# The first scores of a decoder layer: norm, query product and stacks by token halves, key stacks in two groups, GpSimd moved behind the first split

## Chip, cores and metric

The kernel runs on the 8 cores of one Trainium2 chip. Each core takes one of the eight batch rows (512 tokens of 256 features) through the whole layer, and no core needs another. The metric is the device time of the slowest core in microseconds (us). The engines are named as the profile names them: PE (TensorE matmul), PEld (its weight load), DVE (VectorE), ACT (ScalarE), POOL (GpSimd) and SP (SyncE, which only issues DMAs here).

## What is computed

```python
x = norm(x + linear_attention(x))            # elu+1 features, 16 heads of 16
x = norm(x + cross_attention(x, ctx, ctx))   # below
x = norm(x + moe_ffn(x))                     # top 2 of 4 experts, low-rank deltas on one FFN

def cross_attention(query, key, value):
    q, k, v = split_heads(query @ Wq.T + bq), split_heads(key @ Wk.T + bk), split_heads(value @ Wv.T + bv)
    attn = softmax(q k^T / sqrt(16))         # 16 heads, 512 x 512
    return (attn v) @ Wo.T + bo
```

The change lies at the seam between the first and the second line: from the end of the linear attention to the first softmax scores of the cross attention.

## The kernel before

Every engine has its program written out by hand, in order, and engines meet only at semaphores (`wait_ge`, `then_inc`); nothing reorders an engine's own list. The program order of each engine is therefore the schedule.

At the seam, these steps follow each other:

1. The linear attention ends with `attT` (attention output, transposed), and PE forms its output projection `w_o` in two halves of two token tiles (L1083). DVE adds the residual, takes the norm's statistics (`ln_stats(0, ...)`, by halves h = 0, 1), POOL raises the variance to -1/2 (`rsqrt_var`, L449) and forms `shift` = -mean x rstd. `ln_apply` then normalises the four token tiles of `x1`: the even ones on DVE, the odd ones on ACT.
2. PE projects V from the context (L1086), transposes the four tiles of `x1` (L1094), and when ACT and DVE have copied both feature chunks of `x1T`, multiplies by `w_q2` for the first feature chunk, 512 tokens at once (L1102).
3. Queries and keys are each split into three bf16 parts (high, middle, low). A score is then one matmul over 96 rows, six 16-row terms: `QS` holds the query terms, `KS` the key terms, one slot per head. The keys are split early, and SP moves them into `KS` by 12 DMAs of 128 KB: `stack_K(part, ...)` for each part, in each part for both groups of eight heads (`a` = 0, 1; L377), all on one semaphore `KS_in`. For the queries of the first four heads PE does the same with selection matrices, `pick_part` into four PSUM banks (L1106), and ACT copies each bank into `QS` (`pick_copy`). The other heads' queries go by DMA (`stack_Q`).
4. `max_scores(n)` (L1133): 64 tiles of 128 queries x 512 keys, four heads x four token tiles for each of four groups. DVE takes each row's negative maximum, `row_max` (L812), from a ring of three PSUM banks. After every eight tiles (two heads) the maxima are split into three bf16 parts; the first and the last such split run on DVE (`split_max`, L825 to L834), the others on POOL. PE transposes the parts (`max_rows`, L1143), ACT copies them into `QS` as three more rows (`rows_copy`), and only then can `scores(p)` (L1160) and the exponentials (L645) of those heads start. Twelve tiles (`MAX_LEAD`) run ahead of the first `scores`.
5. From there on 32 pairs of scores, exponentials and later `values` follow in one long, interleaved loop, and after it the output projection, the second norm and the FFN.

POOL's list at this place is: the residual bias on `x`, the low parts of the keys, the two norm halves, a triangle mask, a wait for all of `KS_in`, two memsets (`stack`, `selrho`), the bias add for `x1b` (used only after the cross attention), and the split of the second query chunk (L495 to L499). `keep_warm` puts matmuls on PE whose output is not used.

## Time and profile before

| What | Value |
|---|---|
| Median of 3 runs | 160.1 us (159.78 to 161.25) |
| The profiled execution's own time | 158.65 us |
| Its span, slowest core (7) | 156.9 us; all cores 155.2 to 156.9 us |
| Mean granted PE clock of the cores | 0.962 to 0.981 |
| Busy over the span (core 7) | PE 87%, DVE 64%, ACT 45%, POOL 40% |

The span runs from the first to the last instruction of the core; the execution's own time is 1.75 us longer. All times inside the kernel below are us from the start of core 7's span. "Idle before" in a row is the time the engine stood still ahead of that instruction, with what ended it.

### The profile page before, as it was taken

Reading aid. Unit: us, or ns where it says so; the run is one execution under the profiler, and the core shown is the slowest. Engines: PE = TensorE matmul, PEld = TensorE weight load, DVE = VectorE, ACT = ScalarE, POOL = GpSimd, SP = SyncE. Lnnn points to the kernel's source line nnn. Section 1 sums busy time; section 2 is a strip of 40 time slices with the busy share of each in tenths; the row PEclk is TensorE's granted clock in tenths of the full one; section 3 lists DMA queues with packets and bytes.
Section 4 is the critical chain, followed back from the end, with each engine's and each line's share of the span. In section 5 each row is a group of like instructions: output and inputs, shape, how many; then the busy total and the mean of one; then the engine's idle time right before and its main releaser. Section 6 shows DMA issues by size and latency. Waiting matters only on the chain.

```text
span 156.9 us, 2145 instructions; the slowest of 8 cores (155.2 to 156.9 us)
## 1 busy us (share of the span) xinstructions
PE 136.7 (87%) x748; PEld 70.5 (45%) x748; DVE 100.7 (64%) x227; ACT 71.4 (45%) x101; POOL 62.0 (40%) x100
## 2 busy tenths in 40 slices
PE   6799999996395999999989989989997998999900
PEld 2134566862140333333223322422655983699900
DVE  2006666856179789868768785358283575999881
ACT  3018305231331266775877787684307105764011
POOL 6899910740097010214466060000025300799331
PEclk9999999999999599999999999999999999999996
DMA  4899100699932325920000000000000000000003
GB/s 131 205 314 299 32 0 4 130 111 114 112 36 76 110 59 143 330 74 0 0 2 4 0 0 0 0 4 0 0 0 0 6 0 0 0 0 4 0 0 134
DMA packets 8008, 9.55 MB, mean 61 GB/s; under 512 B 2045, under 2 KB 5885, under 8 KB 7998
## 3 DMA queue, kind: packets, MB, share of 16 engines
q1 hardware_dynamic: 7294, 8.57, 24.4%
q10 hardware_dynamic: 704, 0.86, 1.9%
q8 instruction: 6, 0.10, 0.2%
q14 instruction: 4, 0.03, 0.1%
HBM read 5.94 MB, written 0.52 MB: 41 GB/s over the span
## 4 chain that ended last, share of the span: by engine, by line
PE 60%; DVE 12%; DMA 9%; ACT 8%; SPq 5%; issue 2%; POOL 1%; ACTq 0%; POOLq 0%; DVEq 0%
PE ps L1170 10%; PE ps L1287 7%; PE ps L1160 7%; PE ps L1309 6%; PE ps L1133 6%; DMA KS<-k_part 6%; SPq L377 5%; DVE nm L812 4%; ACT QS L573 4%; DMA w_dq<-in_attn_Wdq 4%; PE ps L1017 3%; PE ps L1011 3%; PE ps L1143 3%; PE ps L1046 2%; DVE stats L707 2%
## 5 line engine op out<-in xcount | busy, mean ns | idle before, releaser
L812 DVE TENSOR_REDUCE nm<-ps 128x1 f32<-128x512 f32 x64 | 41.0, 686 | 14.6 <-PE ps L1133 14.6
L645 ACT ACTIVATE prob<-ps 128x1024 f32<-128x1024 f32 x32 | 31.9, 1023 | 11.0 <-PE ps L1160 10.9
L1133 PE MATMUL ps<-KS,QS 96*128 96x512 bf16 x64 | 22.9, 390 | 2.5 <-DMA KS<-k_part 2.4
L1160 PE MATMUL ps<-QS,KS 99*128 99x512 bf16 x64 | 19.3, 389 | 0.7 <-ACT QS L573 0.2
L1170 PE MATMUL ps<-prob,V 128*32 128x512 f32 x128 | 16.8, 604 | 1.6 <-ACT O L573 1.1
L544 POOL TENSOR_TENSOR hid_part<-prob,hid_part 128x512 fp32r<-128x512 f32 x7 | 11.9, 1736 | 11.5 <-ACT hid_part L573 11.5
L449 POOL TENSOR_TENSOR rstd<-vareps,half 128x2 f32<-128x2 f32 x6 | 4.5, 748 | 29.9 <-DVE vareps L713 29.9
L573 ACT ACTIVATE QS<-ps 3x1024 bf16<-3x1024 bf16 (+1 forms) x11 | 9.3, 862 | 14.4 <-PE ps L1143 9.6
L1133 PEld LDWEIGHTS ps<-KS,QS 96*128 96x128 bf16 x64 | 6.3, 99 | 20.2 <-DVE nm L812 11.8
L1032 PE MATMUL ps<-warm 128*128 128x512 bf16 x42 | 14.1, 438 | 1.2 <-DVE warm L700 1.2
L1309 PE MATMUL ps<-w_out_part,hid_part 128*128 128x256 f32 x96 | 12.5, 289 | 0.0
L1287 PE MATMUL ps<-x2T_part,w_i_part 128*128 128x256 f32 (+1 forms) x72 | 12.5, 327 | 0.0
L1309 PEld LDWEIGHTS ps<-w_out_part,hid_part 128*128 128x128 f32 x96 | 12.0, 189 | 0.3
L513 POOL CAST nm_part<-nm 128x8 bf16<-128x8 f32 x6 | 1.1, 190 | 27.0 <-DVE nm L812 27.0
L1287 PEld LDWEIGHTS ps<-x2T_part,w_i_part 128*128 128x128 f32 x72 | 10.2, 190 | 1.2 <-issue 0.2
L736 DVE SCALAR_TENSOR_TENSOR qT<-qexp,qT 128x512 f32<-128x512 f32 x2 | 1.4, 693 | 12.6 <-ACT qexp L578 12.6
L1160 PEld LDWEIGHTS ps<-QS,KS 99*128 99x128 bf16 x64 | 5.3, 99 | 8.9 <-ACT QS L573 3.1
L569 ACT ACTIVATE x<-x,shift,rstd 128x256 f32<-128x256 f32 x4 | 2.4, 599 | 13.3 <-POOL shift L453 13.3
L985 DVE TENSOR_TENSOR prob<-prob,O 128x512 f32<-128x512 f32 x8 | 7.8, 970 | 0.3
L1143 PE MATMUL ps<-identb,nm_part 128*3 128x128 bf16 x64 | 5.0, 223 | 2.4 <-DVE nm_part L834 2.3
L1032 PEld LDWEIGHTS ps<-warm 128*128 128x128 bf16 x42 | 4.4, 107 | 6.0 <-issue 2.1
L439 POOL MEMSET KS<- 3x8192 bf16 x1 | 6.9, 6919 | 0.1
(183 smaller groups left out, 212.3 us busy)
## 6 DMA issues: line engine op xcount, KB each, us to landing
KS<-k_part SPq DMA_DIRECT2D x12, 128.0 KB, 5.8
QS<-q_part SPq DMA_DIRECT2D x18, 64.0 KB, 2.6
w_i<-in_ffn_WiT SPq DMA_DIRECT2D x1, 1024.0 KB, 6.8
w_out<-in_ffn_WoT SPq DMA_DIRECT2D x1, 1024.0 KB, 10.9
xT<-in_xT SPq DMA_DIRECT2D x2, 256.0 KB, 4.2
ctxT<-in_ctxT ACTq DMA_DIRECT2D x1, 512.0 KB, 10.0
x<-in_x SPq DMA_DIRECT2D x1, 512.0 KB, 11.0
out<-x SPq DMA_DIRECT2D x2, 256.0 KB, 2.2
```

Of the source, the lines that this page charges most:

```text
L377: sp.dma_start(KS[t * DH:(t + 1) * DH, a * HL:(a + 1) * HL, :], k_part[part][a * P // 2:(a + 1) * P // 2, :, :]).then_inc(KS_in, 16)
L544: nc.gpsimd.tensor_tensor(hid_part[1][:, f % HID, :], hid[:, f, :], hid_part[0][:, f % HID, :].bitcast(F32), ALU.subtract).then_inc(hid_lo, 1)
L573: return nc.scalar.activation(dst, src, ACT.Copy)
L645: nc.scalar.activation(prob[:, u % PROBS, 2 * i:2 * i + 2, :], ps[:, SC[p % 2]:SC[p % 2] + 2, :], ACT.Exp, scale=SCALE).then_inc(exp_done, 1)
L812: nc.vector.reduce_max(nm[:, g % 2, t, j:j + 1], ps[:, RING_BANK["max", n], :], AX_X, negate=True)\
L1032: nc.tensor.matmul(ps[:, bank, :], warm[:, 0:P], warm[:, :], start=True, stop=True)
L1133: nc.tensor.matmul(ps[:, bank, :], QS[0:ROWS, slot(g, j), chunk(t)], KS[0:ROWS, slot(g, j), :], start=True, stop=True).then_inc(mx_done, 1)
L1143: last = nc.tensor.transpose(ps[ROWS:MROWS, bank, :].bitcast(BF16)[:, a * T + t * P:a * T + (t + 1) * P], nm_part[:, g % 2, t, :, 2 * i + ...
L1160: last = nc.tensor.matmul(ps[:, SC[p % 2] + a, :], KS[0:MROWS, head, chunk(kt)], QS[0:MROWS, head, :], start=True, stop=True)
L1170: last = nc.tensor.matmul(ps[32 * j:32 * j + 32, OB, :], V[:, kt, GH * g + j, :], prob[:, u % PROBS, j, :], start=(kt == 0), stop=(kt == K ...
L1287: nc.tensor.matmul(ps[:, f % Z, ts], w_i_part[w][:, c * F + f * P:c * F + (f + 1) * P], x2T_part[a][:, c, ts], start=(n == 0 and c == 0 an ...
L1309: last = nc.tensor.matmul(ps[:, Z + j // 2, (j % 2) * D:(j % 2 + 1) * D], hid_part[a][:, f % HID, chunk(j)], w_out_part[w][:, f * D:(f + 1 ...
```

## The change

- **Linear attention's end.** The key-value context of each feature chunk gets its own PSUM bank and its own mask step (`ctx_mask(c)`), `q_sum(1)` stands between them on DVE, and the attention product runs chunk by chunk. The first half of the key projection moves from ahead of that product to behind it.
- **Loads.** `ctxT` is issued by SP, fourth in its list, and no longer by ACT.
- **Norm and query product by token halves.** `x1` tiles 0 and 1 are normalised on ACT, 2 and 3 on DVE. PE transposes and projects tokens 0 to 255 first (`project_Q(0)`), then tokens 256 to 511; the split of the first query chunk and the `pick` matmuls of the first two heads follow the halves. The V projection is cut by token tile and put between these steps.
- **First maxima.** `tile_at` orders the first tiles as two heads x two token tiles of the first half, then of the second half.
- **Key stacks.** SP sends all six DMAs of heads 0 to 7 first, then the other six, on two semaphores; the first tile waits for the first group alone.
- **POOL.** The `x1b` add moves ahead of the key-stack wait, behind the end of the first query chunk's split; the second chunk's split waits for the end of the first `split_max`.

The diff, cut to its core:

```diff
             load(w_u[:, :], d["attn_Wu"], w_u_in)
+            load(ctxT[:, :, :], c_v, ctxT_in)
...
-            act.dma_start(ctxT[:, :, :], c_v).then_inc(ctxT_in, 16)
...
-            stack_K(0, khi_ready)
-            stack_K(1, kmid_ready)
-            stack_K(2, klo_ready)
-            stack_Q(0, 0, qhi_ready, 1)
...
+            sp.wait_ge(khi_ready, C)
+            stack_K(0, 0)
+            sp.wait_ge(kmid_ready, C)
+            stack_K(1, 0)
+            sp.wait_ge(klo_ready, C)
+            stack_K(2, 0)
+            for part in range(NSPLIT):
+                stack_K(part, 1)
+            stack_Q(0, 0, qhi_ready, 2)
...
+            rsqrt_var(0, 0)
+            pool.wait_ge(ve_ready[0], 2)
+            nc.gpsimd.tensor_tensor(rstd[0][:, 2:4], vareps[0][:, 2:4], half[:, 2:4], ALU.pow).then_inc(rstd_ready[0], 1)
...
-            pool.wait_ge(KS_in, 16 * 2 * NTERM)
+            pool.wait_ge(x1_act, 2)
+            pool.wait_ge(x1_dve, 2)
+            pool.wait_ge(qlo_ready, 2)
+            add_bias(x1b, x1, bo2_row, x1b_ready)
+            for a in range(2):
+                pool.wait_ge(KS_in[a], 16 * NTERM)
             step(nc.gpsimd.memset(stack[:, :, :, :], 0.0))
...
-            pool.wait_ge(qhi_ready, C)
+            pool.wait_ge(nm_split, 1)
+            pool.wait_ge(qhi_ready, 3)
...
+            def ctx_mask(c):
+                dve.wait_ge(ctx_done, c + 1)
+                bank = CTX_BANK[c]
+                nc.vector.tensor_tensor(ctxbd[:, c, 0:P], ps[:, bank, 0:P], blockmask[:, :], ALU.mult)
+                nc.vector.tensor_scalar(ctxbd[:, c, P:P + HL], blockmask[:, 0:P:DH], ps[:, bank, P:P + 1], None,
+                                        ALU.mult).then_inc(ctx_ready, 1)
...
-            copy(x1T[:, 0, :], ps[:, 6, :]).then_inc(x1T_act, 1)
+            copy(x1T[:, :, tokens(0)], ps[:, X1T_BANK[0], :].rearrange("p (c t) -> p c t", c=C)).then_inc(x1T_act, 1)
+            act.wait_ge(x1T_done, 2)
+            copy(x1T[:, 0, tokens(1)], ps[:, X1T_BANK[1], tokens(0)]).then_inc(x1T_act, 1)
...
-            Q_high(0, 0)
-            for j in range(GH):
-                pick_copy(j)
-            Q_high(1, OB)
+            for h in range(2):
+                Q_high(0, h, tokens(h), h + 1)
+            for m in range(GH):
+                pick_copy(m)
+            Q_high(1, OB, slice(0, T), 3)
...
             pe.wait_ge(w_v2_in, 16)
-            for h in range(2):
-                project_rows(3 + h, ctxT, w_v2, h, V_done)
...
+            for kt in range(KT - 1):
+                if kt == 2:
+                    pe.wait_ge(res_1, 2)
+                project_V(kt)
+            for j in range(NT // 2):
+                pe.wait_ge(x1_act, j + 1)
+                x1_columns(j, ((X1T_BANK[0], 0), (X1T_BANK[0], T // 2)))
+            project_V(KT - 1)
...
+            project_Q(0)
+            pe.wait_ge(kr_ready, C)
+            for j in range(NT // 2, NT):
+                pe.wait_ge(x1_dve, j - 1)
+                x1_columns(j, ((X1T_BANK[1], 0), (X1T_BANK[2], 0)))
+            keep_warm(MX[0], 2)
...
+            project_Q(1)
...
+            def pick_halves(h, part):
...
+                for j in range(GH // 2):
+                    last = nc.tensor.matmul(ps[0:ROWS, PICK_BANK[h], tokens(j)], pick[part][:, j, :],
+                                            q_part[part][:, 0, tokens(h)], start=(part == 0 and j == 0),
+                                            stop=(part == NSPLIT - 1), skip_group_check=True)
...
-                    pe.wait_ge(KS_in, 16 * 2 * NTERM)
-                if g == 0 and t == 0:
-                    pe.wait_ge(pick_ready, j + 1)
+                    pe.wait_ge(KS_in[0], 16 * NTERM)
+                if n in PICK_READY:
+                    pe.wait_ge(pick_ready, PICK_READY[n])
                 if n == GH * NT:
+                    pe.wait_ge(KS_in[1], 16 * NTERM)
                     pe.wait_ge(QS_in[0], 16 * NTERM)
...
+            max_scores(9)
+            project_half(OB, w_q2, x1T, chunk(1), 1, Q_done)
+            keep_warm(SC[1], 3)
+            max_rows(0)
```

On PE, from the V projection (`w_v`) over the transposes of `x1` and the query product (`xT,w_q`) to the first maxima tile (`KS,QS`), the kernel before has:

```order
L1025 MATMUL ps<-w_v,ctxT 128x256 x8
L1094 MATMUL ps<-ident,x 128x128 x8
L1032 MATMUL ps<-warm 128x512 x4
L1011 MATMUL ps<-xT,w_q 128x512 x2
L1106 MATMUL ps<-q_part,pick 96x512 x9
L1133 MATMUL ps<-KS,QS 128x512
```

The first tile comes behind one transposition block, one 512-token query product and the picking of three whole heads. The same stretch of PE now:

```order
L1112 MATMUL ps<-w_v,ctxT 128x256 x6
L1119 MATMUL ps<-ident,x 128x128 x4
L1112 MATMUL ps<-w_v,ctxT 128x256 x2
L1126 MATMUL ps<-xT,w_q 128x256 x2
L1119 MATMUL ps<-ident,x 128x128 x4
L1057 MATMUL ps<-warm 128x512 x2
L1126 MATMUL ps<-xT,w_q 128x256 x2
L1057 MATMUL ps<-warm 128x512 x2
L1155 MATMUL ps<-q_part,pick 96x256 x8
L1190 MATMUL ps<-KS,QS 128x512
```

Transposes and query product stand twice, at half the width, with a quarter of the V projection between the first pair, and eight half-width picks of two heads are all that stands ahead of the first tile.

On DVE, between the norm's last step (`x<-x,mv,rstd`) and the first eight maxima, the kernel before has:

```order
L722 TENSOR_SCALAR x<-x,mv,rstd 128x256 x2
L803 COPY xT<-ps 128x512
L782 TENSOR_TENSOR V<-ps,rows 128x16x16 x4
L847 SCALAR_TENSOR_TENSOR qexp<-ps,cols,q_part 128x512
L850 CAST q_part<-qexp 128x512
L852 TENSOR_TENSOR q_part<-qexp,q_part 128x512
L812 TENSOR_REDUCE nm<-ps 128x1 x8
```

and now:

```order
L802 TENSOR_TENSOR V<-ps,rows 128x16x16 x2
L823 TENSOR_SCALAR x<-x,mv,rstd 128x256 x2
L802 TENSOR_TENSOR V<-ps,rows 128x16x16
L827 COPY xT<-ps 128x256
L802 TENSOR_TENSOR V<-ps,rows 128x16x16
L872 SCALAR_TENSOR_TENSOR qexp<-ps,cols,q_part 128x256
L875 CAST q_part<-qexp 128x256
L877 TENSOR_TENSOR q_part<-qexp,q_part 128x256
L872 SCALAR_TENSOR_TENSOR qexp<-ps,cols,q_part 128x256
L875 CAST q_part<-qexp 128x256
L877 TENSOR_TENSOR q_part<-qexp,q_part 128x256
L835 TENSOR_REDUCE nm<-ps 128x1 x8
```

Two of the four V bias adds have moved ahead of the norm's last step, and the query split stands twice at half the width.

On POOL, from the triangle mask to the second split of maxima, with what each instruction waits for, before:

```order
L479 AFFINE_SELECT tri<-tri 128x64 [waits setup_pool]
L482 MEMSET stack 128x800 [waits KS_in,setup_pool]
L483 MEMSET selrho 96x128 [waits setup_pool]
L484 MEMSET selrho 3x128
L443 TENSOR_TENSOR x1b<-x,rows 128x256 [waits ln_odd0,ln_even0,setup_pool]
L443 TENSOR_TENSOR x1b<-x,rows 128x256 x3
L495 TENSOR_TENSOR qexp<-qT,q_part 128x512 [waits q2_ready,qhi_ready]
L497 CAST q_part<-qexp 128x512 [waits qr_pool]
L499 TENSOR_TENSOR q_part<-qexp,q_part 128x512 [waits qmid_pool]
L513 CAST nm_part<-nm 128x4x2 [waits mx_free]
```

and now:

```order
L491 AFFINE_SELECT tri<-tri 128x64 [waits setup_pool]
L454 TENSOR_TENSOR x1b<-x,rows 128x256 [waits x1_dve,qlo_ready,x1_act,setup_pool]
L454 TENSOR_TENSOR x1b<-x,rows 128x256 x3
L499 MEMSET stack 128x800 [waits KS_in1,KS_in0]
L500 MEMSET selrho 96x128 [waits setup_pool]
L501 MEMSET selrho 3x128
L508 TENSOR_TENSOR qexp<-qT,q_part 128x512 [waits qhi_ready,q2_ready,nm_split,setup_pool]
L510 CAST q_part<-qexp 128x512 [waits qr_pool]
L512 TENSOR_TENSOR q_part<-qexp,q_part 128x512 [waits qmid_pool]
L526 CAST nm_part<-nm 128x4x2 [waits mx_free]
```

The bias add has passed the memsets, the memsets keep their wait for all key stacks, and the query split has the end of DVE's first split as one more wait.

## Rows read from the trace of the kernel before

**Rows 1.** Chain that ended last, 18 to 56 us: start, duration, what.

```profile
20.22 2.12 PE ps L1066 x16
...
26.54 0.65 SPq L377
...
34.35 8.65 DMA KS<-k_part
...
54.38 0.83 PE ps L1160 x2
```

**Rows 2.** Timeline 22 to 62 us, query side: start, busy, engine, line, operation [idle before].

```profile
37.11 0.69 ACT L614 ACTIVATE q_part<-ps,cols 128x512 bf16<-128x512 f32 x1 [2.30 <-PE ps L1011]
...
40.28 1.56 ACT L573 ACTIVATE QS<-ps 96x512 bf16<-96x512 f32 x3 [2.48 <-PE ps L1106]
...
43.05 0.39 PE L1133 MATMUL ps<-KS,QS 96*128 96x512 bf16 x1 [2.37 <-DMA KS<-k_part]
```

**Rows 3.** The key stacks' DMAs, line 377: ns min/median/max to issue; us to landing.

```profile
L377 SPq DMA_DIRECT2D KS<-k_part x12: 578/585/1427, 26.5 to 34.3; - x12
...
DMA to landing us min/median/max: 3.5/5.8/8.7
```

**Rows 4.** Timeline 22 to 62 us: the first maxima, their split and their rows.

```profile
45.42 3.78 DVE L812 TENSOR_REDUCE nm<-ps 128x1 f32<-128x512 f32 x6 [0.39 <-PE ps L1133]
...
49.81 1.17 POOL L499 TENSOR_TENSOR q_part<-qexp,q_part 128x512 bf16<-128x512 f32 x1
...
49.99 1.01 DVE L831 CAST nm_part<-nm 128x8 bf16<-128x8 f32 x1
...
52.17 1.02 ACT L573 ACTIVATE QS<-ps 3x1024 bf16<-3x1024 bf16 x1 [4.41 <-PE ps L1143]
...
55.46 6.67 DVE L812 TENSOR_REDUCE nm<-ps 128x1 f32<-128x512 f32 x11 [0.78 <-PE ps L1133]
```

**Rows 5.** The casts of DVE's two splits (49 and 98 us): ns min/median/max.

```profile
L825 DVE CAST nm_part<-nm x2: 176/350/524, 49.2 to 97.9; 128x8 bf16<-128x8 f32 x2
L831 DVE CAST nm_part<-nm x2: 172/591/1010, 50.0 to 98.3; 128x8 bf16<-128x8 f32 x2
```

**Rows 6.** Stretches: busy of PE, PEld, DVE, ACT, POOL; PE clock, DMA share, GB/s.

```profile
40.00:43.00 3.00, 0.68 (x3) 0.12 (x1) 0.00 (x0) 1.56 (x3) 0.00 (x0) 1.00 1.11 110
...
47.00:51.00 4.00, 2.05 (x8) 0.37 (x6) 3.90 (x7) 0.76 (x2) 3.15 (x4) 1.00 0.24 75
51.00:55.00 4.00, 3.65 (x15) 1.56 (x16) 2.75 (x6) 1.02 (x1) 0.00 (x0) 0.58 0.35 108
...
64.00:68.00 4.00, 4.00 (x28) 1.55 (x27) 3.08 (x5) 2.49 (x3) 0.00 (x0) 1.00 0.87 302
```

**Rows 7.** Timeline 22 to 62 us: output projection and norm.

```profile
25.76 3.69 PE L1025 MATMUL ps<-w_o,attT 128*128 128x256 f32 x16
...
31.02 0.60 ACT L569 ACTIVATE x<-x,shift,rstd 128x256 f32<-128x256 f32 x1 [3.06 <-POOL shift L453]
...
31.81 0.86 POOL L449 TENSOR_TENSOR rstd<-vareps,half 128x2 f32<-128x2 f32 x1 [0.82 <-DVE vareps L713]
```

**Rows 8.** Groups by shape, 0 to 60 us: busy us, mean ns | idle before.

```profile
L727 DVE COPY kv<-ps 128x256 f32<-128x256 f32 x4 | 1.7, 422 | 0.0
...
L482 POOL MEMSET stack<- 128x800 bf16 x1 | 0.8, 764 | 9.4 <-DMA KS<-k_part 9.4
```

**Rows 9.** Timeline of POOL from 57 us: its splits of maxima.

```profile
58.01 0.19 POOL L513 CAST nm_part<-nm 128x8 bf16<-128x8 f32 x1 [7.04 <-DVE nm L812]
...
69.67 0.19 POOL L513 CAST nm_part<-nm 128x8 bf16<-128x8 f32 x1 [5.82 <-DVE nm L812]
```

**Rows 10.** Timeline of SP, 26 to 60 us.

```profile
37.83 16.76 SPq L385 DMA_DIRECT2D QS<-q_part  x18
...
58.46 0.50 SPq L353 DMA_DIRECT2D w_i<-in_ffn_WiT  x1
```

**Rows 11.** The page's DMA issues: KB each, us from issue to landing.

```profile
ctxT<-in_ctxT ACTq DMA_DIRECT2D x1, 512.0 KB, 10.0
```

More of the change, by code:

```diff
@@ L61 @@
 COLUMNS_AFTER = 28
-Q1_AFTER = (1, 3)
 PROBS = 6
@@ L226, in decoder_layer @@
         w_q2_in = sem("w_q2_in")
-        KS_in = sem("KS_in")
+        KS_in = [sem(f"KS_in{a}") for a in range(2)]
         QS_in = [sem(f"QS_in{c}") for c in range(C)]
@@ L255, in decoder_layer @@
         shift_ready = [sem(f"shift_ready{i}") for i in range(3)]
-        ln_even = [sem(f"ln_even{i}") for i in range(3)]
-        ln_odd = [sem(f"ln_odd{i}") for i in range(3)]
+        ln_even = {2: sem("ln_even2")}
+        ln_odd = {2: sem("ln_odd2")}
+        x1_act, x1_dve = sem("x1_act"), sem("x1_dve")
         x1T_done, x1T_act, x1T_dve, x1b_ready = sem("x1T_done"), sem("x1T_act"), sem("x1T_dve"), sem("x1b_ready")
@@ L1097, in _, with project_V, x1_columns @@
-            keep_warm(SC[1], 4)
+            def project_V(kt):
+                for c in range(C):
+                    last = nc.tensor.matmul(ps[:, V_BANK[kt // 2], kt % 2 * D:(kt % 2 + 1) * D], ctxT[:, c, chunk(kt)],
+                                            w_v2[:, c, :], start=(c == 0), stop=(c == C - 1))
+                last.then_inc(V_done, 1)
+            def x1_columns(j, at):
+                for c in range(C):
+                    bank, first = at[c]
+                    last = nc.tensor.transpose(ps[:, bank, first + j % 2 * P:first + (j % 2 + 1) * P], x1[:, j, chunk(c)],
+                                               ident[:, :])
+                if j % 2:
+                    last.then_inc(x1T_done, 1)
@@ new lines, in project_Q @@
+            def project_Q(h):
+                for c in range(C):
+                    last = nc.tensor.matmul(ps[:, h, tokens(0)], w_q2[:, c, chunk(0)], x1T[:, c, tokens(h)],
+                                            start=(c == 0), stop=(c == C - 1))
+                last.then_inc(Q_done, 1)
+            pe.wait_ge(w_v2_in, 16)
+            for kt in range(KT - 1):
+                if kt == 2:
+                    pe.wait_ge(res_1, 2)
+                project_V(kt)
+            for j in range(NT // 2):
+                pe.wait_ge(x1_act, j + 1)
+                x1_columns(j, ((X1T_BANK[0], 0), (X1T_BANK[0], T // 2)))
@@ L1098, in _ @@
+            project_V(KT - 1)
             pe.wait_ge(x1T_act, 1)
-            pe.wait_ge(x1T_dve, 1)
             pe.wait_ge(w_q2_in, 16)
             pe.wait_ge(kr_ready, 1)
-            project(0, w_q2, x1T, chunk(0), Q_done)
-            def pick_part(j, part):
-                ins = nc.tensor.matmul(ps[0:ROWS, PICK_BANK[j], :], pick[part][:, j, :], q_part[part][:, 0, :],
-                                       start=(part == 0), stop=(part == NSPLIT - 1))
-                if part == NSPLIT - 1:
-                    ins.then_inc(picked, 1)
+            project_Q(0)
@@ new lines, in _ @@
+            pe.wait_ge(kr_ready, C)
+            for j in range(NT // 2, NT):
+                pe.wait_ge(x1_dve, j - 1)
+                x1_columns(j, ((X1T_BANK[1], 0), (X1T_BANK[2], 0)))
+            keep_warm(MX[0], 2)
+            pe.wait_ge(x1T_act, 2)
+            pe.wait_ge(x1T_dve, 1)
+            project_Q(1)
[4 more added lines that the diff above has]
+                                            stop=(part == NSPLIT - 1), skip_group_check=True)
+                if part == NSPLIT - 1:
+                    last.then_inc(picked, 1)
@@ L1112, in _, with pick_head @@
+            def pick_head(j):
+                for part in range(NSPLIT):
+                    last = nc.tensor.matmul(ps[0:ROWS, PICK_BANK[j], :], pick[part][:, j, :], q_part[part][:, 0, :],
+                                            start=(part == 0), stop=(part == NSPLIT - 1))
+                last.then_inc(picked, 1)
             taken = []
```

185 lines of the change are left out of this document (91 added, 94 removed).

## Prediction

> **What bounds the kernel now.** The table's busy shares say PE, but they are averages, so I read the chain that ended last next. From 55 us to the end it is mostly PE work. Ahead of that stands one long detour: from 26.54 us it runs through SP's twelve key-stack issues and an 8.65 us landing to the first maxima tile at 43.05 us [rows 1], where PE has idled 2.37 us on that DMA [rows 2]. Second, what would be late without it: the query side. ACT's first pick copy starts at 40.28 us and takes about 0.58 [rows 2], so PE could have begun the first tile at about 40.95 us; the key stacks alone cost 2.1 us. Third, what follows the first tile: DVE needs 0.63 us per tile (six in 3.78) [rows 4], eight of them, then the four-step split, which takes 2.0 us here (49.23 to 51.22) because its casts stretch: the second lasts 1.01 us, from 49.99 to 51.00, while a POOL instruction runs from 49.81 to 50.98 [rows 4]. The same casts take 0.17 to 0.18 us at 98 us, where POOL is still [rows 5]. Fourth, PE itself: it is busy 2.05 of 4 us from 47 to 51 us, and from 51 to 55 us its granted clock averages 0.58 [rows 6], that is mostly the 1.2 GHz level. So the transposed maxima and the first `scores` (54.38 us) [rows 1] come late and slow. From the thirteenth tile, at 55.46 us [rows 4], one fixed loop follows. I therefore predict where that thirteenth tile lands and carry the shift to the end.
>
> **The change part by part.**
>
> *End of the attention.* Before, the eight products of L1066 start at 20.22 us [rows 1], behind all four mask steps. Now the first chunk's four start as soon as PE has finished the second context chunk, about 18.9 us, and the last four wait for the second mask until about 20.0. But the half key projection that filled PE's gap comes behind them, 0.86 us of PE work, so the transposes start only about 0.2 us earlier. Bounds: 0 to 0.9 us. I take 0.2; everything below starts with it, from the output projection at 25.76 [rows 7] on.
>
> *Loads.* `ctxT` landed 10.0 us after its issue [rows 11], at 12.2 us, and PE touches it at 18.9 before and 21 now. SP's later loads move back by one issue, half a microsecond, and share the same bytes. All were there many microseconds early: nothing, unless one lands 5 us later.
>
> *Norm and query product by halves.* The first `shift` reaches ACT 0.2 us before its 31.02 [rows 7]; two applies end at about 31.9 (the second half a microsecond behind the first). PE fills the wait with three quarters of V, transposes tiles 0 and 1 by 32.4, and ACT copies both chunks by 33.0. Sixteen fp32 pieces of this width took 3.69 us [rows 7], 0.22 each, so `project_Q(0)` ends at 34.25, where before the whole product ended at 37.1 [rows 2]. ACT is in order: it must first take the second half's columns, which PE transposes at 34.0 to 34.65 (the rstd of 31.81 + 0.86 - 0.2 [rows 7] has long let DVE make those tiles), so the first half's high part is ready at 35.4, not 34.7. DVE has one V add in front and then three half-width steps of about 0.42 [rows 8] or less: low part at 36.7. PE meanwhile ends `project_Q(1)` at 36.4, picks the first half of two heads by 37.5, ACT copies it by 38.1. First tile: 38.2 us, if the keys are there.
>
> *Key stacks.* The twelve landings grow from 3.5 to 8.7 us behind their issues, with the median at 5.8 [rows 3], while the DMA engines are full at 110 GB/s [rows 6]: they are served in turn. The sixth issue is at about 30 us now as before, so the sixth lands at about 35.9. It needs to be there at 38.2: 2.3 us to spare, the wait is gone. The other six land at 42.8 as before; the first tile that reads them, tile 16, comes at about 50.5. They now stand behind the wait for the low key parts (29.2), which ends before SP gets there.
>
> *First maxima.* DVE starts at 38.6. PE has picks and a quarter of a microsecond of late query product between the tiles, so I add 0.25 us to eight times 0.63: the last maximum ends at 43.9 us (49.2 before).
>
> *Split, and POOL held back.* POOL's three query-split instructions now wait for the split, so it takes 0.8 us: 44.7 (51.22 before, so 1.2 us of the gain is this). Its memsets still wait for all key stacks, at 42.8: `stack` 0.76 us [rows 8] and two short ones, to about 44.2, beside the split's start. If they held up the casts as the query split did, the split could end up to 0.8 us later; I take 0.1. The Trainium skill's page "SBUF — State Buffer", section "Who interferes with whom", has VectorE casts and GpSimd share one port pair that the first holds for its whole instruction. The 1.01 us cast agrees; by that rule the memsets count too and the sum would be 153.3 instead of 152.6.
>
> *Rows and scores.* PE first ends the second half of the late query product and three warm matmuls (45.1), transposes the maxima in 0.6, and ACT, which has that query chunk's two passes in front (1.35 us, to 46.0), copies the rows by 47.0, against 53.2 [rows 4]. PE stands still 0.8 us there, not 2.3, so I expect the full clock: first `scores` at 47.1, the thirteenth tile on DVE at 47.95. Before 55.46: **7.5 us**.
>
> *What the new waits hold up.* POOL: behind its wait for the split are the second query chunk (46.0 to 49.1) and then the split of tiles 8 to 15. That one began at 58.01 [rows 9] when tile 15 was done, so 50.5 now: 1.4 us to spare. SP: the second chunk's stacks, issued until 54.6 [rows 10], end at about 52.7 and land by 55.5; the first tile that reads them, tile 32, comes after the split at 69.67 [rows 9], so after 62. The FFN weights, issued at 58.46 [rows 10], leave only about 2.4 us earlier, and POOL first wants them behind that same split; level, and with 3.8 us of idle POOL behind. `x1b` is wanted near the end. ACT's wait for the second columns is priced above.
>
> *Sum.* 158.65 us for the profiled execution less 7.5 is 151.15. The median of the runs is 1.45 above that execution, so **152.6 us**.
>
> **Rivals.**
>
> *The key stacks still bind.* If DMAs of one queue overlap, the first six land with the last, at 42.8. Then the first tile is at 42.9, eight maxima run without a gap to 48.4, and the thirteenth tile is at 51.9: 3.5 us gained, 156.6 us. For it: six transfers in a row now read the same 64 partitions. Against it: the landings of 3.5, 5.8 and 8.7 us in turn [rows 3]. The Trainium skill, "DMA: Bandwidth & Descriptors", section "Two DMAs through the same engine are not ordered", says that nothing orders DMAs across the 16 engines; by that rule this rival would be the case, and the trace speaks against it as far as it goes. Chance 0.10.
>
> *The clock falls once more.* PE is thin from 36 to 38 us and from 45 to 47 us. If it drops as at 51 us, four microseconds at a mean of 0.58 [rows 6] cost up to 1.5 us on the path: 154.1 us. For it: 2.05 busy of 4 us was enough. Against it: 0.68 busy of 3 us at 40 us was not followed by a drop on this core [rows 6]. Chance 0.17.
>
> *The clock stays low in the loop.* If PE, started on a thinner stretch, enters the loop at 1.2 GHz and stays there, the loop is PE work without a gap (4.00 of 4 us at 1.00) [rows 6], and each 4 us of it takes 8. About 9 us of that eats the gain of 7.5 and makes the kernel over 1% slower: 162 us for 9.2 us. Against it: in the trace the clock came back within 4 us. Chance 0.03.
>
> *It does not do what it says:* the norm halves bring nothing since ACT's order binds them. Then the first tile comes at 40.95, where the unsplit query path would have it: 2.75 us of the 7.5 are lost, 155.3 us. Chance 0.05.
>
> **How the numbers follow.** Forecast 152.6 us at 0.65, with 151.2 to 153.6 as its own range (0.9 more at the attention's end and the run's scatter below, 0.8 of memsets above). The rest stands above it: 154.1 (0.17), 155.3 (0.05), 156.6 (0.10), 162 (0.03). Eight in ten: 151.0 to 155.8. A measurement of this kernel tells 1% from no change, so faster means below 158.5: all cases but the last, and a little for an unseen loss. Faster 0.94, same 0.03, slower 0.03.
>
> **What would show it.** First tile on PE near 38 us with a wait for ACT, not for a DMA; eight maxima without gaps; both casts of the first split near 0.18 us; first `scores` near 47; no stretch at a clock of 0.6 there; from then on the old loop, 7.5 us earlier. The prediction is wrong if the first tile waits for `KS_in0`, if POOL's split of tiles 8 to 15 starts late, or if the loop itself gets longer.

## The result and the profile after

The changed kernel takes 152.17 us (median of four runs, 151.34 to 152.72) where the kernel before, beside it, takes 160.68 (159.78 to 161.67): a ratio of 0.9465, 95% interval 0.9382 to 0.9548. Two more measurements of it, each beside its own runs of before, gave 152.10 us (ratio 0.9562, 0.9518 to 0.9605) and 153.02 us (0.9574, 0.9511 to 0.9637). The prediction was 152.6 us, range 151.0 to 155.8. The profiled execution takes 151.72 us, its slowest core (1) has a span of 150.0 us.

Medians and ratios here and below leave out the executions in the slower state, in which the cores of one die are slower at a lower granted clock (means down to 0.81) or the time lies over 1.5% above the kernel's fastest; the profiles of before_groups and sum_behind_fills come from two of the latter kind, so from them only cores with a full clock are compared in time.

I read the timeline on core 3 (span 149.8 us), because there the output projection starts at 25.74 us, and on the core shown of before at 25.76 [rows 7]: what differs behind that point is the change. Columns as in [rows 2]. A *stand* below is a stretch in which an engine is idle, and a *fall* is the granted clock going down from 2.4 to 1.2 GHz (from 1.00 to 0.50 in the rows; the mean of a stretch that holds part of one lies between).

```profile
25.74 3.69 PE L1050 MATMUL ps<-w_o,attT 128*128 128x256 f32 x16
...
34.87 0.38 ACT L585 ACTIVATE xT<-ps 128x256 f32<-128x256 f32 x1 [1.66 <-PE ps L1119]
35.15 0.47 ACT L631 ACTIVATE q_part<-ps,cols 128x256 bf16<-128x256 f32 x1
35.44 1.10 PE L1126 MATMUL ps<-xT,w_q 128*128 128x256 f32 x4 [0.18 <-DVE xT L827]
...
37.67 0.59 ACT L585 ACTIVATE QS<-ps 96x512 bf16<-96x512 f32 x1 [0.61 <-PE ps L1155]
38.41 0.38 PE L1190 MATMUL ps<-KS,QS 96*128 96x512 bf16 x1 [0.56 <-ACT QS L585]
...
41.62 0.76 POOL L499 MEMSET stack<- 128x800 bf16 x1 [0.32 <-DMA KS<-k_part]
42.81 1.29 DVE L835 TENSOR_REDUCE nm<-ps 128x1 f32<-128x512 f32 x2 [0.31 <-PE ps L1190]
44.13 0.17 DVE L848 CAST nm_part<-nm 128x8 bf16<-128x8 f32 x1
...
44.54 0.17 DVE L854 CAST nm_part<-nm 128x8 bf16<-128x8 f32 x1
...
46.27 1.02 ACT L585 ACTIVATE QS<-ps 3x1024 bf16<-3x1024 bf16 x1
46.41 1.15 POOL L508 TENSOR_TENSOR qexp<-qT,q_part 128x512 f32<-128x512 f32 x1 [3.54 <-ACT qT L659]
47.43 0.59 PE L1217 MATMUL ps<-QS,KS 99*128 99x512 bf16 x2 [0.76 <-ACT QS L585]
48.28 7.30 DVE L835 TENSOR_REDUCE nm<-ps 128x1 f32<-128x512 f32 x12 [0.50 <-PE ps L1190]
...
50.83 0.19 POOL L526 CAST nm_part<-nm 128x8 bf16<-128x8 f32 x1 [1.35 <-DVE nm L835]
```

Read it from the top: the first tile comes at 38.41 us and waits for ACT's copy, no longer for a DMA (43.05, [rows 2]); the casts of the split last 0.17 us (0.52 and 1.01, [rows 4, 5]); the first `scores` start at 47.43 (54.17 on before's timeline); DVE's thirteenth tile at 48.28 (55.46, [rows 4]). The stretches of PE on the same core (busy, PE clock, DMA share, GB/s):

```profile
44.00:48.00 4.00, 3.24 (x19) 1.00 0.11 34
48.00:52.00 4.00, 3.90 (x19) 1.00 0.34 107
```

PE is busy 3.24 of the 4 us around the rows of maxima, and the clock stays at its upper level, 2.4 GHz, where it fell before [rows 6]. It stays there on all eight cores from 36 to 60 us, in each of the three profiles of this kernel.

**Segments.** As long as the clock is full and no DMA or GpSimd instruction comes late, all cores have the same offsets between the landmarks A and B below, to a few hundredths of a microsecond (C to 0.4). So each kernel below is measured by three segments: from the start of the output projection to the first maxima tile (A), from there to the first `scores` (B), from there to the end of the span (C). Ranges are over the eight cores of the profiled execution; where the clock fell on some, they stand apart.

| kernel | A | B | C |
|---|---|---|---|
| before | 17.05 to 17.32 | 10.17 to 11.87 (the clock falls on all eight) | 102.4 to 103.8 |
| after (cores 2 to 7; cores 0 and 1 in the last section) | 12.66 to 12.67 | 9.02 to 9.03 | 102.3 to 102.4 |
| before_both | 15.26 to 15.27 | 8.90 to 8.91 | 102.3 |
| before_groups | 15.26 to 15.28 | 9.64, 9.67; fallen 9.79 to 11.34 | 102.3 to 103.5 |
| before_pool | 17.00 to 17.31 | 8.92; fallen 10.60, 10.61 | 102.3 to 102.5 |
| keys_by_part | 16.04 to 17.02 | fallen 10.62 to 12.09 | 102.3 to 102.4 |
| no_split_wait | 12.67 to 12.68 | 9.02 to 9.03 | 102.3 |
| sum_behind_fills | 12.67 to 12.68 | 9.60 to 9.82; fallen 9.97 to 10.41 | 102.3 to 102.4; fallen 103.7 to 105.1 |
| late_query_tile6 | 12.67 to 12.68 | 8.94 to 8.95 | 102.3 |
| late_query_tile6_free | 12.67 to 12.68 | 9.82 to 9.83; fallen 9.82 | 102.3; fallen 103.7 |
| no_fillers | 12.43 to 12.45 | 8.88 to 8.89 | 102.3 to 102.5 |
| columns_first_rows_first | 12.07 to 12.09 | 8.46 to 8.55 | 102.3 to 102.5 |

### The profile page after: what moved, and what is told of

Read it like the earlier page. It is cut to its first block, busy times and chain, and to the rows that moved or that the text cites. A ratio compares the mean times of both kernels' runs of the same rounds, so it can differ in the third digit from the quotient of the medians.

```text
span 150.0 us, 2168 instructions; the slowest of 8 cores (147.2 to 150.0 us)
## 1 busy us (share of the span) xinstructions
PE 133.9 (89%) x757; PEld 73.0 (49%) x757; DVE 100.1 (67%) x230; ACT 72.0 (48%) x103; POOL 61.3 (41%) x99
## 4 chain that ended last, share of the span: by engine, by line
PE 72%; ACT 9%; DVE 9%; DMA 4%; issue 2%; POOL 1%; ACTq 0%; POOLq 0%; DVEq 0%
PE ps L1227 11%; PE ps L1351 8%; PE ps L1217 7%; PE ps L1373 7%; PE ps L1190 6%; ACT QS L585 5%; PE ps L1042 5%; DMA w_dq<-in_attn_Wdq 4%; PE ps L1050 3%; PE ps L1112 3%; PE ps L1036 2%; PE ps L1071 2%; PE ps L1200 2%; DVE nm L835 2%; DVE stats L729 2%
## 5 line engine op out<-in xcount | busy, mean ns | idle before, releaser
L1190 PE MATMUL ps<-KS,QS 96*128 96x512 bf16 x64 | 22.4, 381 | 0.7 <-ACT QS L585 0.6
L460 POOL TENSOR_TENSOR rstd<-vareps,half 128x2 f32<-128x2 f32 x5 | 3.6, 726 | 29.3 <-DVE vareps L735 29.3
L1057 PE MATMUL ps<-warm 128*128 128x512 bf16 x41 | 12.8, 422 | 1.2 <-DVE warm L722 1.2
L585 ACT ACTIVATE hid_part<-prob 128x512 fp32r<-128x512 f32 x7 | 4.4, 632 | 4.9 <-PE ps L1373 3.1
L1227 PEld LDWEIGHTS ps<-prob,V 128*32 128x32 f32 x128 | 2.6, 108 | 8.5 <-issue 4.2
```

The lines of the kernel that those rows point to most:

```text
L585: return nc.scalar.activation(dst, src, ACT.Copy)
L1057: nc.tensor.matmul(ps[:, bank, :], warm[:, 0:P], warm[:, :], start=True, stop=True)
L1190: nc.tensor.matmul(ps[:, bank, :], QS[0:ROWS, slot(g, j), chunk(t)], KS[0:ROWS, slot(g, j), :], start=True, stop=True).then_inc(mx_done, 1)
L1227: last = nc.tensor.matmul(ps[32 * j:32 * j + 32, OB, :], V[:, kt, GH * g + j, :], prob[:, u % PROBS, j, :], start=(kt == 0), stop=(kt == K ...
```

## The experiments

Each was timed in five rounds beside the kernel before, four kernels to a chip.

| kernel | median us | before beside it | ratio (95%) |
|---|---|---|---|
| after_again | 152.10 | 159.28 | 0.9562 (0.9518 to 0.9605) |
| keys_by_part | 158.48 | 159.28 | 0.9934 (0.9897 to 0.9972) |
| no_split_wait | 151.46 | 159.28 | 0.9527 (0.9502 to 0.9552) |
| sum_behind_fills | 153.56 | 159.28 | 0.9649 (0.9615 to 0.9684) |
| late_query_tile6 | 151.77 | 159.10 | 0.9557 (0.9501 to 0.9613) |
| late_query_tile6_free | 153.64 | 159.10 | 0.9636 (0.9579 to 0.9693) |
| no_fillers | 151.08 | 159.10 | 0.9520 (0.9475 to 0.9564) |
| before_both | 154.02 | 159.10 | 0.9716 (0.9661 to 0.9772) |
| before_groups | 156.65 | 159.77 | 0.9818 (0.9722 to 0.9914) |
| before_pool | 158.11 | 159.77 | 0.9899 (0.9817 to 0.9981) |
| columns_first_rows_first | 152.02 | 159.77 | 0.9515 (0.9455 to 0.9575) |
| after_third | 153.02 | 159.77 | 0.9574 (0.9511 to 0.9637) |

### The base: after_again, after_third

No edit. 

> The changed kernel once more, as the base of the three that follow. Expected 152.2 us as before, within 0.6; first maxima tile on TensorE at 37.9 to 38.7 us, split of the first eight maxima 0.8 us long, thirteenth tile on VectorE about 48.0 to 48.5 us. An open question beside it: the profiled core of the changed kernel ran TensorE at a granted clock of 0.81 to 0.86 from 16 to 32 us, where every core of the kernel before showed 1.00. If this is the kernel's own doing, two cores of eight should show it again; if not, it should be gone or on other cores.

> The changed kernel once more beside the three before it, on the same chip, as their base: 152.2 us, within 0.6; granted clock 1.00 from 16 to 60 us on all cores, as in its second run and not as in its first.

The first is as expected in time (152.10 us), the second 0.8 us above, more than the 0.6 allowed, with the same segments A and B to 0.02 us. The granted clock of 0.81 that the first profile had up to 32 us (last section) came in neither; the change doesn't bring it by itself.

### The key stacks: keys_by_part

```diff
             sp.wait_ge(khi_ready, C)
-            stack_K(0, 0)
+            for a in range(2):
+                stack_K(0, a)
...
-            for part in range(NSPLIT):
-                stack_K(part, 1)
...
                 if n == 0:
                     pe.wait_ge(KS_in[0], 16 * NTERM)
+                    pe.wait_ge(KS_in[1], 16 * NTERM)
```

> The changed kernel with the key stacks in the old order (each key part for all sixteen heads before the next part), so that the first tile waits for all twelve. Theory of the prediction (transfers are served in turn, the last lands about 41.3 us in the changed kernel's trace, 42.8 in the prediction): TensorE waits for a DMA before the first tile, which comes at 41.5 to 42.9 instead of 38.2 to 38.7, and most of that stays: 2.8 to 4.2 us more, 155.0 to 156.4 us. Rival (the order was not what hid the stacks, the query path binds in both): first tile within 0.5 us of 38.5 and 152.2 us.

158.48 us, by the ratios 5.9 above the base, more than either theory had. Core 2's timeline, and its stretches as above:

```profile
42.73 0.59 PE L1192 MATMUL ps<-KS,QS 96*128 96x512 bf16 x1 [4.53 <-DMA KS<-k_part]
```

```profile
40.00:44.00 4.00, 1.27 (x5) 0.76 1.00 103
44.00:48.00 4.00, 4.00 (x12) 0.50 0.00 0
```

The wait itself is about as priced (2.8 to 4.2 us): segment A is 3.4 to 4.4 us longer. Behind it the granted clock falls to 0.50, its lower level of 1.2 GHz, and that on all eight cores: segment B grows by 1.6 to 3.1 us as well, though nothing in it was edited. The order of the key stacks pays twice here: for the wait, and for the clock behind the wait.

### The wait for the split: no_split_wait, late_query_tile6 and late_query_tile6_free

```diff
-            pool.wait_ge(nm_split, 1)
             pool.wait_ge(qhi_ready, 3)
```

> The changed kernel without GpSimd's wait for the first split; nothing else differs. Theory of the prediction (holding GpSimd back is what keeps the split at 0.8 us, worth 1.2 us): the split's casts stretch to 0.5 and 1.0 us and the time goes up by about 1.2, to 153.4 us. Rival (the wait never binds: in the changed kernel's trace GpSimd's query split starts at 46.66 us on the release of the second query chunk by ScalarE, 1.5 us after the split has ended at 45.16; the later place of that chunk's product on TensorE does what the wait was credited with): split again 0.8 us, GpSimd again released by ScalarE, 152.2 us, no difference.

No difference: 151.46 us beside 152.10, with overlapping intervals of the ratios, and segments equal to 0.01 us. The timeline of its slowest core:

```profile
44.53 0.17 DVE L853 CAST nm_part<-nm 128x8 bf16<-128x8 f32 x1
...
46.41 1.15 POOL L507 TENSOR_TENSOR qexp<-qT,q_part 128x512 f32<-128x512 f32 x1 [2.79 <-ACT qT L658]
```

POOL is released by ACT, as in the changed kernel itself. The wait never binds: PE now forms the second half of the late query product after tile 9 (after tile 3 before), and so ACT hands that chunk over 1.5 us after the split is done. To see what the wait is worth where it does bind, the product was put earlier, with the wait and without it:

```diff
-            for n in range(6, 9):
+            maxima(6, 7)
+            project_half(OB, w_q2, x1T, chunk(1), 1, Q_done)
+            for n in range(7, 9):
                 maxima(n, n + 1)
                 keep_warm(SC[1], 1)
             max_scores(9)
-            project_half(OB, w_q2, x1T, chunk(1), 1, Q_done)
```

> The changed kernel with the second half of the late query product (two fp32 pieces, 0.86 us) placed after tile 6 instead of after tile 9, in the place of one filler; GpSimd still waits for the split. In the changed kernel's trace ScalarE takes that chunk in two passes (1.29 us) right in front of the copy of the rows, and TensorE stands 0.77 us before the first scores on that copy. If those passes are on the path: ScalarE is done with them about 44.2 us, the rows are copied at 45.4 to 46.4, first scores at 46.5 instead of 47.2, about 0.7 us gained: 151.5 us where the two runs of the changed order gave 151.7 to 152.9. GpSimd should now be released by the split, not by ScalarE: the wait binds here. Rival (the loop behind takes the gain back): 152.2 us.

> The same as the kernel before it, without GpSimd's wait for the split. Here the second query chunk is ready at about 44.2 us, when the split (43.9 to 44.7 us) is under way, so the wait is what keeps GpSimd off. If GpSimd's instructions stretch VectorE's small steps (0.17 us alone, 0.65 to 0.69 us beside the sum x1b in the run where that lay over the split): three steps of the split at 0.4 to 0.65 us, split end 0.7 to 1.4 us later, 152.2 to 152.9 us, which is 0.7 to 1.4 us over the held version. Rival (the wait is worth nothing wherever the product stands): the two within 0.3 us.

Held (core 1):

```profile
44.23 0.69 DVE L835 TENSOR_REDUCE nm<-ps 128x1 f32<-128x512 f32 x1 [0.39 <-PE ps L1190]
...
45.88 1.15 POOL L508 TENSOR_TENSOR qexp<-qT,q_part 128x512 f32<-128x512 f32 x1 [1.70 <-DVE nm_part L857]
...
46.54 1.02 ACT L585 ACTIVATE QS<-ps 3x1024 bf16<-3x1024 bf16 x1 [1.25 <-PE ps L1200]
```

Free (core 7, whose whole timeline lies 1.1 us later):

```profile
46.51 1.15 POOL L507 TENSOR_TENSOR qexp<-qT,q_part 128x512 f32<-128x512 f32 x1 [1.68 <-ACT qT L658]
46.64 1.05 DVE L856 TENSOR_TENSOR nm_part<-nm,nm_part 128x8 bf16<-128x8 f32 x1
47.83 0.61 PE L1199 MATMUL ps<-identb,nm_part 128*3 128x128 bf16 x8 [1.05 <-DVE nm_part L856]
```

With the wait POOL is now released by DVE's split; without it the last step of the split, begun while POOL's instruction runs, ends with it and lasts 1.05 us. Segment B: 0.88 us longer without the wait, and on three of the eight cores the clock falls behind the longer stand (0.57 to 0.59 from 48 to 52 us), which makes segment C 1.4 us longer there. The times, 151.77 and 153.64 us, point the same way, though the intervals of their ratios overlap. So the wait is worth 0.9 us and more with the product there, and nothing with the product where the change has it. The earlier place brought 0.08 us of segment B, not the 0.7 I expected: the product's two pieces stand ahead of tile 7, DVE waits 0.39 us for it, the split ends 7.0 us behind the first tile instead of 6.5, and ACT, free early, waits 1.25 us for PE's transposes.

### GpSimd's other move: sum_behind_fills

```diff
...
-            add_bias(x1b, x1, bo2_row, x1b_ready)
             for a in range(2):
                 pool.wait_ge(KS_in[a], 16 * NTERM)
             step(nc.gpsimd.memset(stack[:, :, :, :], 0.0))
...
+            add_bias(x1b, x1, bo2_row, x1b_ready)
...
             pool.wait_ge(nm_split, 1)
```

> The changed kernel with GpSimd's sum x1b (2.8 us, four instructions) moved back behind its wait for the key stacks and its three fills, as it was before; the wait for the first split stays behind it. If GpSimd's instructions stretch VectorE's casts: the fills come at about 41.3 to 42.6, the sum at 42.6 to 45.4, over the split at 44.4, which takes 1.6 to 2.0 us instead of 0.8, so 0.7 to 1.2 us more: 152.9 to 153.4 us. If only the fills or nothing of GpSimd matters to the split: 152.2 us and a split of 0.8 us.

153.56 us; ratio 0.9649 against 0.9562 (after_again) and 0.9527 (no_split_wait) on the same chip. Core 1, where the clock stays full:

```profile
42.91 2.77 POOL L454 TENSOR_TENSOR x1b<-x,rows 128x256 f32<-128x256 f32 x4
43.88 0.46 DVE L849 CAST nm_part<-nm 128x8 bf16<-128x8 f32 x1
44.37 0.64 DVE L852 TENSOR_TENSOR nm<-nm,nm_part 128x8 f32<-128x8 f32 x1
45.05 0.65 DVE L855 CAST nm_part<-nm 128x8 bf16<-128x8 f32 x1
...
46.05 0.61 PE L1201 MATMUL ps<-identb,nm_part 128*3 128x128 bf16 x8 [0.71 <-DVE nm_part L858]
```

Three of the four steps last until the POOL instruction beside them ends (four in 2.77 us): the split takes 2.0 us instead of 0.8, and segment B 0.6 to 0.8 us longer on the four cores with a full clock. On core 6 all four steps are stretched, PE stands 1.42 us, and its clock falls:

```profile
48.00:52.00 4.00, 3.48 (x9) 0.53 0.30 103
```

Here lies what the prediction put down to the wait: the move of `x1b` ahead of the fills, together with the later query product, keeps POOL off the split.

### Parts of the change on the kernel before: before_both, before_groups, before_pool

The grouped stacks are the change's own; POOL's order is this:

```diff
...
+            pool.wait_ge(qlo_ready, 1)
+            add_bias(x1b, x1, bo2_row, x1b_ready)
             pool.wait_ge(KS_in, 16 * 2 * NTERM)
             step(nc.gpsimd.memset(stack[:, :, :, :], 0.0))
...
-            add_bias(x1b, x1, bo2_row, x1b_ready)
...
+            pool.wait_ge(nm_split, 1)
```

> The kernel before with two parts of the change alone: key stacks of the first eight heads first, and GpSimd in the changed order (the sum x1b ahead of the fills, held back until the first split); norm, query product and picks as before. By the prediction's terms: first tile at 40.95 instead of 43.05 (2.1 us) and a split of 0.8 instead of 2.0 us (1.2 us), so 3.3 us off the thirteenth tile, and the fall of the clock at 51 us gone or not (about 1.3 us): 154.8 to 156.1 us for 159.4; the token halves would then be worth the rest, 2.5 to 4. Rival (the halves carry it, these two alone are hidden behind the query path): 158 to 159.4 us.

> The kernel before with the grouped key stacks alone (first eight heads sent first, first tile waits for those six transfers). The prediction's price of it: first tile at 40.95 instead of 43.05 us, 2.1 us. Behind it the split is stretched as before (2.0 us), so TensorE still stands about 2.3 us there. If the fall of the granted clock at 51 us hangs on that stand, it stays, and the gain is the 2.1 us alone: 157.2 us for 159.3. Rival (the 2.4 us stand on the key stacks is what lets the clock fall later): clock 1.00 throughout and about 1.3 us more, 155.9 us.

> The kernel before with GpSimd's new order alone (the sum x1b ahead of the fills, held back until the first split). The prediction's price of it: split 0.8 instead of 2.0 us, 1.2 us, and with it TensorE's stand before the transposed maxima goes from about 2.3 to 1.1 us. First tile still at 43.05 us behind the key stacks. If the fall of the clock hangs on the stand before the transposed maxima, it is gone too: 156.8 us for 159.3. Rival (the stand of 2.4 us on the key stacks brings the fall by itself): clock still low for some microseconds after 43 us on most cores, 158.1 us.

Both parts (core 3):

```profile
40.91 0.38 PE L1140 MATMUL ps<-KS,QS 96*128 96x512 bf16 x1 [0.34 <-ACT QS L579]
...
48.01 0.61 PE L1150 MATMUL ps<-identb,nm_part 128*3 128x128 bf16 x8 [1.11 <-DVE nm_part L840]
```

Stacks alone (core 1):

```profile
49.80 1.01 DVE L835 CAST nm_part<-nm 128x8 bf16<-128x8 f32 x1
...
51.16 1.01 PE L1148 MATMUL ps<-identb,nm_part 128*3 128x128 bf16 x8 [2.30 <-DVE nm_part L838]
```

POOL's order alone (core 2), and the stretch of core 1 there:

```profile
45.65 0.39 PE L1135 MATMUL ps<-KS,QS 96*128 96x512 bf16 x1 [2.35 <-DMA KS<-k_part]
...
53.09 1.16 POOL L497 TENSOR_TENSOR qexp<-qT,q_part 128x512 f32<-128x512 f32 x1 [6.17 <-DVE nm_part L836]
```

```profile
44.00:48.00 4.00, 4.00 (x9) 0.64 0.01 1
```

Both together: 154.02 us, 4.5 below before by the ratio and 5.1 by the medians, a little more than was expected, with the clock full on all eight cores. Segment A is 15.26 (the 40.91 us of the first tile were predicted as 40.95), B is 8.91.

Stacks alone: 2.9 us by the ratio, 3.1 by the medians, between the 2.1 and 3.4 of the two theories. The trace speaks for the first: A as above, but the split is stretched, PE stands 1.45 to 2.30 us at the transposes, and the clock falls on six cores.

POOL's order alone: 1.6 us by the ratio, 1.7 by the medians, between the 2.5 and 1.2 of the theories, and in the trace both halves are seen: no core falls at the transposes; on three, the stand of 2.1 to 2.4 us at the key stacks brings the fall by itself and costs 1.7 us of segment B (10.60 against 8.92). The other five stand as long (2.10 to 2.38) and don't fall; why, stays open. In this order the late product stands where it did, and the wait for the split binds: POOL is released by DVE.

### The fillers: no_fillers

```diff
-            keep_warm(MX[0], 2)
             pe.wait_ge(x1T_act, 2)
...
-            keep_warm(MX[0], 2)
             pe.wait_ge(V_ready, 2)
...
                 maxima(n, n + 1)
-                keep_warm(SC[1], 1)
...
-            keep_warm(SC[1], 3)
             max_rows(0)
```

> The changed kernel without the filler matmuls of its query and first-maxima stretch (two before the second query product, two behind it, three between tiles 6 to 9, three before the transposed maxima). If the fillers are what keeps the granted clock up where the kernel before fell to 0.5 to 0.8 for some microseconds between 42 and 55 us on every core: the clock falls on most cores within 36 to 52 us and the time rises by 1 to 2.5 us, to 153.2 to 154.7. If the clock stays up because TensorE has no long gap left anyway: clock 1.00 on all cores at 36 to 56 us, and 152.0 us, at most 0.2 less since fillers stand in front of nothing late.

The second theory holds: full clock on all cores from 36 to 64 us. The slowest core's stretch, as above:

```profile
44.00:48.00 4.00, 2.83 (x17) 1.00 0.17 51
```

The longest stands are 0.61 and 0.74 us here. The fillers stood in the way a little: segments A and B are 0.23 and 0.14 us shorter, and the time, 151.08 us, isn't longer.

### A version that goes on: columns_first_rows_first

```diff
...
-            project_Q(0)
...
             for j in range(NT // 2, NT):
                 pe.wait_ge(x1_dve, j - 1)
                 x1_columns(j, ((X1T_BANK[1], 0), (X1T_BANK[2], 0)))
...
+            project_Q(0)
...
-            nc.scalar.activation(q2[:, 1, :], ps[:, OB, :], ACT.Identity, bias=b_q2[:, 1:2]).then_inc(q2_ready, 1)
             rows_copy(0)
+            nc.scalar.activation(q2[:, 1, :], ps[:, OB, :], ACT.Identity, bias=b_q2[:, 1:2]).then_inc(q2_ready, 1)
```

The fillers are left out as in no_fillers.

> The changed kernel with three orders turned: TensorE transposes the second half's columns ahead of the first half's query product instead of behind it, ScalarE copies the rows of the maxima ahead of the unrounded copy of the late query chunk (0.68 us) instead of behind it, and the fillers of this stretch are left out. By the changed kernel's trace the second half's product no longer waits for its columns: first half's high part 0.2 us earlier, second half's 0.7 earlier, low parts of the second half on VectorE about 0.4 earlier, first tile at 37.7 to 37.9 instead of 38.2 us; rows copied 0.5 us sooner after the split. Sum 0.8 to 1.0 us: 151.2 to 151.5 us where the changed kernel gives 152.2. Rival (VectorE or the loop behind takes it back, as it took back the earlier late query product): within 0.3 us of the changed kernel.

152.02 us where the changed kernel beside it takes 153.02, the gain of 0.8 to 1.0 us that was expected. The intervals of the ratios overlap, so the times alone don't settle it; the segments do: A is 0.59 us shorter and B 0.57 on seven cores (0.47 on core 0), C the same, together 1.16, of which the fillers are 0.37. On core 0, the slowest:

```profile
45.28 0.26 DVE L848 CAST nm_part<-nm 128x8 bf16<-128x8 f32 x1
45.31 0.20 POOL L501 MEMSET selrho<- 3x128 bf16 x1
...
46.94 1.02 ACT L585 ACTIVATE QS<-ps 3x1024 bf16<-3x1024 bf16 x1 [0.26 <-PE ps L1198]
...
48.10 0.59 PE L1215 MATMUL ps<-QS,KS 99*128 99x512 bf16 x2 [0.31 <-ACT QS L585]
```

ACT now waits for PE's transposes, and PE 0.31 us instead of 0.76 for the copy. On this core the key stacks landed late and a fill lies over the split: the first cast lasts 0.26 us and ends 0.03 us behind the fill.

## Why the prediction held, and where it didn't

By its own steps, on core 3:

- **First tile.** Predicted 25.56 to 38.2 us from the output projection on, 12.64 us; measured 12.67, step by step (high part of the first half 35.15 us plus 0.47, predicted 35.4 with it done; second half's product ending 36.54, predicted 36.4; pick copy ending 38.27, predicted 38.1: all a shift of 0.1 to 0.2). The two shares were 2.1 for the key stacks and 2.75 for the halves; measured 1.8 to 2.05 (A from 17.05 to 17.32 down to 15.26) and 2.6 (15.26 to 12.67; a remainder, in which all that the change does ahead of the first tile lies, no run has the halves alone). ACT's order, foreseen as a price, is there: its copy at 34.87 stands in front of the high part.
- **Attention's end.** Predicted 0.2 us, taken from 25.76. From the start of the context products to the output projection the eight cores take 8.55 to 9.22 us before (mean 8.89) and 8.34 to 8.90 in the two later profiles (means 8.61 and 8.53): about 0.3, inside the scatter. It doesn't show in core 3's times, as its context products start 0.16 us later than those of core 7 of before.
- **First maxima.** From first tile to eighth maximum predicted 5.7 us; measured 38.41 to 44.10.
- **The split.** 0.8 us, as predicted, but by luck: the mechanism that I gave was the wrong one, and this is the step that failed: "POOL's three query-split instructions now wait for the split". The wait is never what holds them; taking it out changes nothing (no_split_wait). My own numbers spoke against it: they had the split done at 44.7 us, and ACT's two passes over the chunk that POOL needs only at 46.0, so POOL had nothing to start on before. The later query product (which I had in the sum only as work of PE and ACT) and the earlier `x1b` keep POOL away. The 1.2 us came out because two edits whose effect on POOL I had left out did what a third was credited with.
- **The fills.** I had them at 42.8 to 44.2 us beside the split, with up to 0.8 us at stake. On core 3 the key stacks have all landed at 41.5 us, 1.3 earlier than predicted, and the fills run from 41.62 to 42.88, before the split. What the long fill (`stack`, 0.76 us) would have cost there is not shown: it lies beside a step of the split in no profile. One short fill does, in columns_first_rows_first on core 0, and the cast beside it lasts 0.26 us instead of 0.17 and ends 0.03 us behind the fill. Beside GpSimd's two-input instructions and casts it is the same: in all 68 cases in these profiles where a step of a split begins inside one that outlasts it, the step ends 0.02 to 0.03 us behind that instruction, and lasts 0.21 to 1.06 us. Maxima beside them keep their pace (six in 3.68 us). The Trainium skill's page "SBUF — State Buffer", section "Who interferes with whom", has VectorE's casts, where they use both of its port pairs, contend with GpSimd, its two-input operations only with a GpSimd instruction that reads SBUF, and its reductions with none. For the casts and the maxima the traces agree, and for two-input steps beside GpSimd's two-input instructions (0.64 and 1.05 us); that a fill lets a two-input step pass is shown in no run.
- **Rows and scores.** First tile to first `scores` predicted 8.9 us, measured 9.02, with 0.76 us of stand at the copy (0.8 predicted); POOL's split of tiles 8 to 15 at 50.83 with 1.35 us to spare (50.5 and 1.4).
- **The clock.** It stayed full, as forecast. It was worth about what I thought, or a little more: the price that I put on a fall was up to 1.5 us, late_query_tile6_free shows 1.4 (segment C) and before_pool 1.7 (segment B).
- **The sum.** 7.5 us at the thirteenth tile; measured 7.18 on core 3 (55.46 to 48.28). Of the 0.3 that is missing, 0.2 is the attention's end, which this core's times don't show, and 0.1 the rows. The slowest core, 1, shows 6.94: it ran at a granted clock of 0.81 before 32 us. From there to the number two misses offset each other: the profiled execution was to take 151.15 us and took 151.72, and the median, put 1.45 us above it, lies 0.45 above.

Of the rivals, the key stacks that still bind were told apart by the right row: the first tile waits for ACT. The twelve stacks land one behind the other, in the order of their issue, in every profile here; on core 3 the sixth lands at 35.3 us and the last at 41.5 (35.9 and 42.8 predicted). The last issue and the longest landing there:

```profile
L383 SPq DMA_DIRECT2D KS<-k_part x12: 578/584/816, 26.5 to 33.7; - x12
...
DMA to landing us min/median/max: 3.5/5.6/7.8
```

Made to bind, the key stacks cost 5.9 us rather than the 4.0 that I gave them (156.6 against 152.6), because the stand takes the clock with it. The Trainium skill's "TensorE: Matmul & The Clock Gate", section "HAM oscillation — how this bites in real kernels", describes that waits for DMAs between bursts of matmuls leave the next burst at the lower clock. The stretch of keys_by_part agrees (0.50 behind a stand of 4.53 us). The fall with the key stacks gone (0.17) didn't come in the changed kernel, but came in two versions of it in which POOL delays the split. The other two rivals didn't come: the loop runs at the full clock (C of 102.3 us), and A is 2.6 us under the 15.26 of the unsplit query path.

## What to carry to other kernels

Before crediting a new wait with what follows it, look in the trace at what releases the waiting instruction: if another engine comes last, the wait is idle and something else did the work. Price a stand of TensorE with the clock behind it, not with its length alone. And where cores differ by microseconds from one execution to the next, compare segments between landmarks on one core: here A and B of the changed kernel repeat to 0.02 us (on 22 of 24 cores) where its medians differ by 0.9.

## What the runs showed of the hardware

- **A steady granted clock between the levels.** In the first profile of the changed kernel cores 0 and 1 ran at a granted clock of 0.81, neither 1.2 nor 2.4 GHz, from 17 to 32 us, and cores 6 and 7 from 17.7 to 21.2, while the other four showed 1.00. PE was busy without a gap on core 1 from 18 us on. The stretch of core 1 (busy, PE clock, DMA share, GB/s):

```profile
20.00:24.00 4.00, 4.00 (x15) 0.81 0.00 0
```

  It made segment A 13.88 us on core 0 and 13.74 on core 1 instead of 12.67. None of the other 13 profiles here has it, and its cause is open.

- **Falls of the clock and the stands ahead of them.** Cores of eight whose granted clock falls below 0.95 between 36 and 60 us, by the stand of PE before it, in one profile each:

| kernel | stand, us, over the eight cores | cores that fall |
|---|---|---|
| keys_by_part | 3.92 to 4.91 | 8 |
| before | 2.12 to 2.40 at the first tile, then 2.30 at the transposes | 8 |
| before_pool | 2.08 to 2.38 | 3 (2.08, 2.09, 2.33) |
| before_groups | 1.45 to 2.30 | 6 (all but 1.85 and 1.88) |
| sum_behind_fills | 0.62 to 1.42 | 4 (0.98 to 1.42; 0.62 to 0.83 don't) |
| before_both | 1.11 | 0 |
| late_query_tile6_free | 1.05 | 3 |
| the changed kernel (three profiles) and the four versions not named above | up to 0.8 | 0 of 56 |

  Length alone doesn't sort them (2.38 without a fall, 1.05 with one on three cores and without one on five); what else decides was not tried.

- **What sets the slowest core.** The context products start anywhere from 14.6 to 19.8 us. In columns_first_rows_first starts from 15.2 to 18.95 us lead to spans of 146.8 to 150.4. Part of that is the first weights: PE's first product starts at 5.06 us on core 0 and at 4.35 on core 1. More of it is PE's pace behind them, here four matmuls on core 0 and the same four on core 1:

```profile
9.61 3.78 PE L1036 MATMUL ps<-xT,w_dq 128*128 128x512 f32 x4
```

```profile
8.37 1.98 PE L1036 MATMUL ps<-xT,w_dq 128*128 128x512 f32 x4
```

  On up to three of the eight cores of a profile the granted clock shows the slow pace, 0.57 to 0.66 from 8 to 12 us; on this core 0 the profile gives 1.00 there, although its matmuls take twice as long as core 1's. Where no clock falls later, which core is slowest is decided ahead of the part studied here.
